# FFN down layer with the hidden activations stationary and the weights moving

### What does this kernel compute?

```python
def _L0_ffn_ref(x, gate_up_packed, gate_up_scales, down_packed, down_scales):
    w_gu = _dequant_fp4(gate_up_packed, gate_up_scales, 128)   # [2I, H]; one scale for each output and 128 inputs
    w_down = _dequant_fp4(down_packed, down_scales, 128)       # [H, I]
    gate_up = jnp.einsum('bsh,oh->bso', x, w_gu)
    gate, up = gate_up[..., :I], gate_up[..., I:]
    h = silu(gate) * up
    y = jnp.einsum('bsi,hi->bsh', h, w_down)
    rms = jnp.sqrt(jnp.mean(y * y, axis=-1, keepdims=True) + 1e-6)
    return y / rms
# x = layernorm(x + attention(x)); x = layernorm(x + expert(x)); x = layernorm(x + ffn(x))
```

### What was edited?

Down is turned round: h is the stationary operand (128 tokens of it at a time), the weights move with 512 columns, and the sum has tokens on partitions, one bank for each half of the tokens. A scale ratio then belongs to a column, so the ratios are stored to a buffer in DRAM and loaded again as rows, the same on all 128 partitions (11 x 512 values). The last two weight tiles are multiplied by their scales and split in hi and lo parts ahead, by GpSimd; they add to the bank with no ratio step between, which also ends the join and the transposes. Gate and up of a tile share a bank: VectorE scales both in one instruction of 512 columns, ScalarE in two of 256. GpSimd makes h_hi (but for the last two tiles) and `x2`. The order is given by `ffn_place`.

```diff
-_tiles = [("dn", at) for at in range(NI)]
+_tiles = [("dn", at) for at in (*range(NI - 2, NI), *range(NI - 2))]
...
+PAIR_BANKS = (0, 1, 2, 3, 6, 7)
 DOWN_BANKS = (4, 5)
-LAST_DOWN_BANKS = (0, 1)
-HALF_O = NK // 2
+SPLIT = 2
+SUMMED = NI - SPLIT
+
+
+def ffn_place(kind, it, n):
+
+    if kind == "down":
+        return 4 * it + 14.5 + 2 * n if it < SUMMED else 60 + 2 * it + n
+    return 4 * it + 3 * n if it > 3 else ((0, 3, 6, 9), (1, 5, 9.2, 13), (2, 7, 11.8, 16.8), (8, 12.2, 16.5, 20.8))[it][n]
 
 
 def ffn_order():
 
-    waiting = []
-    last = len(ffn_groups()) - 1
-    for n, group in enumerate(ffn_groups()):
-        if n < last:
-            rounds = [([(it, k) for it in group], 1) for k in range(NK)]
-        else:
-
-            it, late = group
-            rounds = [([(it, 0)], 1)] + [([(it, k), (late, k - 1)], 1 if k < NK - 2 else 2) for k in range(1, NK - 1)]
-            rounds += [([(late, NK - 2), (it, NK - 1)], 1), ([(late, NK - 1)], 0)]
-        for at, (steps, downs) in enumerate(rounds):
-            for it, k in steps:
-                yield "gate", it, k
-                yield "up", it, k
-
-            for _ in range(downs):
-                if waiting and waiting[0][0] < (n if at > 0 else n - 1):
-                    yield ("down", *waiting.pop(0)[1:])
-        waiting += [(n, it, half) for it in group for half in range(2)]
-    for _, it, half in waiting:
-        yield "down", it, half
+    uses = [("pair", it, k) for it in range(NI) for k in range(NK)] + [("down", it, c) for it in range(NI) for c in range(NO)]
+    return sorted(uses, key=lambda use: ffn_place(*use))
+
+
+def vector_order():
+
+    return sorted(ffn_order(), key=lambda use: ffn_place(*use) + (1.5 if use[0] == "pair" and use[2] == NK - 1 else 0))
...
+    for kind, it, n in ffn_order():
+        if kind == "pair":
+            yield PAIR_BANKS[it % len(PAIR_BANKS)], (kind, it, n)
+        elif it <= SUMMED:
+            yield DOWN_BANKS[n], (kind, it, n)
...
+    sp.wait_ge(s["ratios_set"], 1)
+    sp.dma_start(ratios.rearrange("(c p) -> p c", p=P), m["ratio_cols"][:, GU_COLS:GU_COLS + DN_COLS],
+                 allow_slow_non_contiguous=True).then_inc(s["ratios_stored"], 16)
+    sp.wait_ge(s["ratios_stored"], 16)
+    sp.wait_ge(s["decoded"], 3)
+    core.wait_full(sp, "v", NC - 1)
+    core.wait_full(sp, "y", NC - 1)
+    for n in range(3):
+        first, count = 4 * n, min(4, NI - 4 * n)
+        sp.dma_start(m[f"rows{n}"][:, :, :].rearrange("p i e -> p (i e)"),
+                     ratios[first * E:(first + count) * E].unsqueeze(0).broadcast_to([P, count * E])).then_inc(s["rows_in"], 16)
     for c in range(NO):
...
+def pair_on_vector(it, k):
+
+    return k == 1 and it > 3 or it < 3 and k != 1 or it == 3 and k < 2 or it == NI - 1 and k == 2
...
+    def scale_pair(it, k):
+        wait_full(act, "pair", it, k)
+        for n in range(2):
+            part = bank("pair", it, k)[:, n * OWN:(n + 1) * OWN]
+            step = nc.scalar.activation(part, part, ACT.Copy, scale=ratio(k * GU_TILES + n * NI + it))
+        step.then_inc(s[f"pair{it % len(PAIR_BANKS)}"], 1)
...
+    def split_scaled(n):
+
+        it = SUMMED + n
+        wait_drained(pool, "dn", it)
+        pool.wait_ge(s["rows_in"], 48)
+        nc.gpsimd.tensor_tensor(m["dn_full"][:, n, :], m["dn"][:, it, :].bitcast(F32), scale_row(m, it), ALU.mult)\
+            .then_inc(s["dn_scaled"], 1)
+        pool.wait_ge(s["dn_scaled"], n + 1)
+        nc.gpsimd.tensor_scalar(m["dn"][:, it, :], m["dn_full"][:, n, :], 1.0, None, ALU.mult).then_inc(s["dn_hi_done"], 1)
+        pool.wait_ge(s["dn_hi_done"], n + 1)
+        nc.gpsimd.tensor_tensor(m["dn_lo"][:, n, :], m["dn_full"][:, n, :], m["dn"][:, it, :].bitcast(F32), ALU.subtract)\
+            .then_inc(s["dn_lo_done"], 1)
+
+    def own_x2(c):
+
+        nc.gpsimd.tensor_scalar(m["x2"][:, c, :], m["x1_own"][:, c, :], m["mv"][:, c, 0:1], m["ln"][:, 1, c:c + 1],
+                                ALU.subtract, ALU.mult).then_inc(s["x2_done"], 1)
+
+    pool.wait_ge(s["x2p_done"], NO)
+    split_scaled(0)
     for it in range(NI - 1):
-        pool.wait_ge(s["h_hi_done"], it + 1)
+        pool.wait_ge(s["h_done"], it + 1)
+        if it < SUMMED:
+            if it >= 4:
+                wait_full(pool, "down", it - 4, 1)
+            nc.gpsimd.tensor_scalar(m["h_hi"][:, it % 4, :], m["h"][:, it % 3, :], 1.0, None, ALU.mult).then_inc(s["h_hi_done"], 1)
+            pool.wait_ge(s["h_hi_done"], it + 1)
+        else:
+            pool.wait_ge(s["late_hi_done"], 1)
         nc.gpsimd.tensor_tensor(m["h_lo"][:, it % 4, :], m["h"][:, it % 3, :], m["h_hi"][:, it % 4, :].bitcast(F32),
                                 ALU.subtract).then_inc(s["h_lo_done"], 1)
+        if it == 3:
+            split_scaled(1)
+        elif it in (5, 6):
+            own_x2(it - 5)
...
+    def scale_pair(it, k):
+        wait_full(dve, "pair", it, k)
+        pair = bank("pair", it, k)[:, :].rearrange("p (n t) -> p n t", n=2)
+        col = k * GU_TILES + it
+        nc.vector.tensor_tensor(pair, pair, m["ratio_cols"][:, col:col + NI + 1:NI].unsqueeze(2).broadcast_to([P, 2, OWN]), ALU.mult)\
+            .then_inc(s[f"pair{it % len(PAIR_BANKS)}"], 1)
...
+    def scale_down(it, c):
+
+        wait_full(dve, "down", it, c)
+        sums = bank("down", it, c)[:, :]
+        nc.vector.tensor_tensor(sums, sums, scale_row(m, it), ALU.mult).then_inc(drain("down", it, c), 1)
+
+    dve.wait_ge(s["rows_in"], 48)
+    for kind, it, k in vector_order():
+        if kind == "down" and it < SUMMED:
             scale_down(it, k)
-            if (it, k) == (NI - 3, 0):
-                product(NI - 1)
-                hidden_hi(NI - 1)
-                dve.wait_ge(s["h_hi_done"], NI)
-                nc.vector.tensor_tensor(m["h_lo"][:, (NI - 1) % 4, :], m["h"][:, (NI - 1) % 3, :],
-                                        m["h_hi"][:, (NI - 1) % 4, :].bitcast(F32), ALU.subtract).then_inc(s["last_lo_done"], 1)
-        elif kind == "up" and k < NK - 1 and up_on_vector(it, k):
-            scale_up(it, k)
-        elif kind == "up" and k == NK - 1 and it < NI - 1:
-
+        elif kind == "pair" and k < NK - 1 and pair_on_vector(it, k):
+            scale_pair(it, k)
+        elif kind == "pair" and k == NK - 1:
             product(it)
-            for n, group in enumerate(ffn_groups()):
-                if it == NI - 2 == group[0]:
-                    hidden_hi(it)
-                elif it == group[-1]:
-                    for each in group:
-                        hidden_hi(each)
-                    if 1 <= n < 1 + NO:
-                        own_x2(n - 1)
+            if it >= SUMMED:
+                hidden_hi(it)
+    dve.wait_ge(s["late_hi_done"], SPLIT)
+    nc.vector.tensor_tensor(m["h_lo"][:, (NI - 1) % 4, :], m["h"][:, (NI - 1) % 3, :],
+                            m["h_hi"][:, (NI - 1) % 4, :].bitcast(F32), ALU.subtract).then_inc(s["last_lo_done"], 1)
...
+    def down(it, c):
+
+        bank_of = bank("down", min(it, SUMMED), c)
+        tokens = slice(c * P, (c + 1) * P)
+        hi, lo = m["h_hi"][:, it % 4, tokens], m["h_lo"][:, it % 4, tokens]
+        if it <= SUMMED:
+            filled = start_use(pe, "down", it, c)
+        else:
+            filled = core.full[TURN["down", SUMMED, c][0]]
+        pe.wait_ge(*((s["h_hi_done"], it + 1) if it < SUMMED else (s["late_hi_done"], it - SUMMED + 1)))
+        if it >= SUMMED:
+            pe.wait_ge(s["dn_lo_done"], it - SUMMED + 1)
+        nc.tensor.matmul(bank_of[:, :], hi, m["dn"][:, it, :], start=(it == 0), stop=False, skip_group_check=True)
+        if it >= SUMMED:
+            nc.tensor.matmul(bank_of[:, :], hi, m["dn_lo"][:, it - SUMMED, :], start=False, stop=False, skip_group_check=True)
+        pe.wait_ge(*((s["h_lo_done"], it + 1) if it < NI - 1 else (s["last_lo_done"], 1)))
+        step = nc.tensor.matmul(bank_of[:, :], lo, m["dn"][:, it, :], start=False, stop=True, skip_group_check=True)
+        if it != SUMMED:
+            step.then_inc(filled, 1)
+
+    def start_pair(it, k):
+
+        banks = len(PAIR_BANKS)
+        if k > 0:
+            pe.wait_ge(s[f"pair{it % banks}"], it // banks * (NK - 1) + k)
+        elif it >= banks:
+            pe.wait_ge(s["h_done"], it - banks + 1)
+        else:
+            start_use(pe, "pair", it, k)
+        return core.full[TURN["pair", it, k][0]]
...
+                for n in range(2):
+                    step = nc.tensor.matmul(bank("pair", it, k)[:, n * OWN:(n + 1) * OWN], gu[:, (n * NI + it) * NK + k, 0:2 * P:2],
+                                            part[:, k, :], start=(k == 0 and i == 0 and n == 0), stop=(i == 1), skip_group_check=True)
...
-    down(NI - 1, (0, 1))
-
-    filled = [start_use(pe, f"out{c}", 0) for c in range(NO)]
-    for o in range(NK):
-        pe.wait_ge(s["joined"], o + 1)
-        for c in range(NO):
```

(133 more changed lines are left out.)

18 lines of the change are left out of this document (3 added, 15 removed), and 2 rows, old and new, of the table BANK_OF.

### What does the profiler show before the change?

The page is one execution under the profiler, slowest core; times in us unless marked ns, Lnnn a source line. Parts: engine busy times, 40 slices in busy tenths (PEclk is TensorE's granted clock), DMA queues, the critical chain, the costliest instruction groups (busy, mean ns, idle before and its releaser), DMA issues.

```text
span 168.0 us, 3289 instructions; the slowest of 8 cores (165.2 to 168.0 us)
## 1 busy us (share of the span) xinstructions
PE 137.5 (82%) x1216; PEld 107.3 (64%) x1216; DVE 129.2 (77%) x256; ACT 91.5 (55%) x193; POOL 58.2 (35%) x76
## 2 busy tenths in 40 slices
PE   0449999799999999989968669897499999999800
PEld 0337888678877877667758455464168689888500
DVE  0077099794979999997796997884868899988572
ACT  4165447705211602503596774736579987886851
POOL 1000299948744794080204843200300531231000
PEclk9999999999999999999999999999969999999955
DMA  4999999300069006900000000000000000000003
GB/s 127 242 307 340 417 310 327 142 4 4 0 130 200 19 2 129 216 6 6 0 0 0 0 0 4 0 0 2 0 4 0 0 4 0 0 4 2 0 0 125
DMA packets 13935, 12.90 MB, mean 77 GB/s; under 512 B 12128, under 2 KB 12128, under 8 KB 13152
## 3 DMA queue, kind: packets, MB, share of 16 engines
q1 hardware_dynamic: 13920, 12.70, 28.1%
HBM read 9.29 MB, written 0.52 MB: 58 GB/s over the span
## 4 chain that ended last, share of the span: by engine, by line
PE 44%; DVE 28%; DMA 11%; ACT 7%; POOL 4%; issue 4%; SPq 0%; DVEq 0%; POOLq 0%
PE scores L1645 8%; DMA gu<-values 6%; DMA raw<-in_wq 5%; PE ps L1629 5%; DVE values L858 3%; PE ps L1645 2%; PE ps L1306 2%; PE ps L1313 2%; PE ps L1310 2%; PE scores L1306 2%; PE scores L1563 2%; PE scores L1310 2%; PE scores L1313 2%; PE ps L1501 2%; DVE masked L915 1%
## 5 line engine op out<-in xcount | busy, mean ns | idle before, releaser
L699 POOL TENSOR_TENSOR rot<-qk,tab 128x256 f32<-128x256 f32 x16 | 15.4, 979 | 25.1 <-ACT qk L456 24.8
L800 POOL TENSOR_TENSOR h_lo<-h,h_hi 128x256 fp32r<-128x256 f32 x10 | 7.6, 775 | 27.4 <-DVE h_hi L1202 27.4
L637 ACT ACTIVATE scores<-scores,ratio_cols 128x256 f32<-128x256 f32 x36 | 14.6, 452 | 2.9 <-PE scores L1645 2.6
L1645 PE MATMUL scores<-x2T_hi,gu 128*128 128x256 f16 x64 | 15.6, 284 | 0.0
L1645 PE MATMUL scores<-x2T_lo,gu 128*128 128x256 f16 x64 | 15.5, 282 | 0.0
L822 DVE TENSOR_TENSOR wqkv_lo<-raw,wqkv_hi 128x512 fp32r<-128x512 f32 x12 | 8.9, 806 | 5.9 <-ACT wqkv_hi L439 5.9
L1210 DVE TENSOR_TENSOR ps<-ps,ratio_cols 128x512 f32<-128x512 f32 x16 | 10.7, 692 | 0.5 <-PE ps L1629 0.4
L915 DVE TENSOR_TENSOR masked<-scores,mask 128x512 f32<-128x512 f32 x16 | 9.9, 680 | 0.8 <-PE scores L1383 0.8
L1325 PE MATMUL ps<-wqkv_hi,xT_hi 128*128 128x512 f32 x24 | 10.0, 416 | 0.0
L1629 PE MATMUL ps<-h_hi,dn 128*128 128x256 f32 x40 | 9.6, 322 | 0.4
L456 ACT ACTIVATE qk<-ps 128x512 f32<-128x512 f32 x6 | 3.5, 598 | 11.0 <-PE ps L1328 8.7
(11 more groups left out here) (247 smaller groups left out, 414.1 us busy)
## 6 DMA issues: line engine op xcount, KB each, us to landing
xb<-in_x SPq DMA_DIRECT2D x2, 512.0 KB, 10.2
raw<-in_wq SPq DMA_DIRECT2D x1, 1024.0 KB, 8.9
raw<-in_wk SPq DMA_DIRECT2D x1, 1024.0 KB, 12.0
raw<-in_wv SPq DMA_DIRECT2D x1, 1024.0 KB, 14.4
wo_raw<-in_wo SPq DMA_DIRECT2D x1, 1024.0 KB, 15.7
mask<-in_masks SPq DMA_DIRECT2D x1, 1024.0 KB, 17.9
w<-in_w SPq DMA_DIRECT2D x1, 1024.0 KB, 18.1
gu_words<-in_gu_words SPq DMA_DIRECT2D x1, 704.0 KB, 19.9
```

The costliest lines, as they stand in the source:

```text
L637: nc.scalar.activation(part, part, ACT.Copy, scale=ratio(k * GU_TILES + it + (NI if kind == "up" else 0)))\
L699: nc.gpsimd.tensor_tensor(m["rot"][:, i], heads, turn, ALU.mult).then_inc(s["rot_parts"], 1)
L800: nc.gpsimd.tensor_tensor(m["h_lo"][:, it % 4, :], m["h"][:, it % 3, :], m["h_hi"][:, it % 4, :].bitcast(F32), ALU.subtract).then_inc(s["h ...
L1645: step = nc.tensor.matmul(bank(kind, it, k)[:, 0:OWN], gu[:, (it if kind == "gate" else NI + it) * NK + k, 0:2 * P:2], part[:, k, :], star ...
```

### How fast was the old version?

| | |
|---|---|
| time, median of 3 (lowest to highest) | 170.46 us (170.21 to 170.59) |
| the profiled execution: its own time, span of its slowest core | 170.04 us, 168.0 us |
| spans of the 8 cores | 165.2 to 168.0 us |
| PE, DVE, ACT, POOL busy over the span | 82%, 77%, 55%, 35% |
| 130 to 140 us: PE, DVE, ACT, POOL busy | 9.88, 9.32, 8.78, 3.77 of 10 us |
| 140 to 150 us: the same | 9.88, 9.23, 8.13, 3.06 of 10 us |
| 150 to 156 us: the same | 5.84, 5.33, 4.68, 0.74 of 6 us |
| granted PE clock, 120 to 130 us and 130 to 156 us | 0.83 and 1.00 |

### What was predicted before the run?

TensorE was taken to pace the stage from first gate/up matmul to first square: 30.5 us of matmuls plus 2.4 us of waits start the first square 3.1 us earlier, so 170.46 - 3.1 gives 167.4 us, range 165.5 to 170.2.

### Did it help?

New time over old: 1.1007, so slower.

| | before | after |
|---|---|---|
| time, median (lowest to highest) | 170.50 us (170.21 to 170.59) | 188.81 us (187.29 to 189.88) |
| ratio, 95% interval | | 1.1007 (1.0948 to 1.1067) |
| profiled execution: its time, span of its slowest core | 170.04, 168.0 us | 187.29, 185.5 us |
| spans of the 8 cores | 165.2 to 168.0 us | 174.3 to 185.5 us |
| start of the FFN (first transpose of `x2p` on TensorE), over the 8 cores | 119.8 to 121.9 us | 123.9 to 135.1 us |

The forecast was 167.4 us. The medians lie 18.3 us apart. In the two profiled executions the span of the slowest core grew by 17.5 us, and the larger part of that lies ahead of the FFN, in a stage whose compute the change does not touch: the last core begins its FFN 13.2 us later (135.1 against 121.9 us). The FFN stage itself is 4.8 us longer on that core (42.1 against 37.3 us), and what follows it 0.4 us shorter.

A forecast was written before the change was run, and what follows sets the result against it.

The forecast's parts named there:

- the sum: FFN, first gate/up matmul to first square: 30.5 us of TensorE matmuls plus 2.4 us of waits; first square 3.1 us earlier.
- the loads of the rows (2.9 MB): Loads of the ratio rows: should land in the expert stage, where the DMA engines are idle.
- The wait for GpSimd: FFN after tile 3: h_lo at 0.775 us and a weight split of some 3.5 us make one down tile 0.8 us late.
- its losing case: FFN: GpSimd's h_hi and h_lo late for every tile, 0.6 us on each of 9; 172.5 us, slower given 0.14.
- TensorE's pace: FFN: gate and up unchanged, 48 down matmuls at 0.23 us, 11.0 us; 30.5 us in all, joins and transposes gone.
- the term for the waits: FFN: full-width pairs at the start 1 us, late down tile 0.8 us, last h 0.6 us; together 2.4 us.
- The first of the forecast's two losing cases: FFN: VectorE falls behind on its full-width scale steps, the saving is eaten; 172.5 us, slower given 0.14.

### Why was the prediction wrong?

**The main cause of the outcome stood in no term of the sum: the store of the ratios.** The forecast spoke of the loads of the rows (2.9 MB) and let them land where the DMA engines are idle. They did so, without a visible cost. Ahead of them 5,632 ratios are written to DRAM one by one, 22 KB in 35.1 us. Beside that store, on the slowest core, ScalarE stands for 3.4 us and TensorE for 5.6 us with nothing to wait for that the profile shows, and the last core starts its FFN at 135.1 us instead of 121.9 us: 13.2 of the 17.5 us by which the span of the slowest core grew (168.0 to 185.5 us). With only the layout of the store changed, to 128 runs of 176 bytes, the changed kernel took 175.1 and 175.3 us, not 187.3 and 188.1 us, and that start was 122.8 us. (The ratios then come back in another order, so its output is not the right one; its instructions and sizes are the same.) With only the store added, the old kernel took 182.0 and 183.3 us, not 170.7 us. The step that failed is the assumption that the change acts from the first gate/up matmul on, at 123.8 us: the store, which is issued at 75.6 us, was put at nothing, without a reason, and measured 11 to 13 us.

**How the store does it is shown in part.** What is held up is TensorE or its signals. Its late stand, wherever it has one, comes ahead of the same matmul, the 825th in the record, both in the changed kernel and in the old kernel with the store added: over 2 us on 10 of 16 cores, up to 6.0 and 7.9 us, where the old kernel has 0.1 us. That speaks for the instruction stream, as does the sixth 16 KB packet of the instruction queue: it takes 4.8 to 10.0 us on these 16 cores, against at most 1.9 us before, and the 825th matmul starts 2.9 to 6.5 us behind its end on all of them. But the packet had landed by then, on some cores before TensorE stood still, and no record names the wait, so this stays an inference. The Trainium skill (Runtime: NRT & Kernel Launch, section on instruction fetch mechanics) has each sequencer refill its instructions in 16 KiB blocks by a DMA queue of its own, with a cost that is "mostly hidden". The size agrees with the packets here; in the kernel before TensorE shows no stand at that matmul, and beside this store it does. The earlier waits are of another kind: ScalarE stands for TensorE's semaphores, which come 2.1 to 5.0 us behind the modelled ends of their matmuls in the changed kernel, and 2.1 to 6.8 us with half of the writes, there also on cores whose 16 KB packets took no more than 3.2 us. What holds those back is open.

**The wait for GpSimd was named and priced too low.** The forecast had one late down tile, 0.8 us, from a split of 3.5 us; its losing case was a chain of h_hi and h_lo that is late for every tile. Measured: the split in the middle took 4.2 us and cost 3.0 us of the stage (42.1 us, against 39.1 us with both splits ahead of the loop, where GpSimd had been idle for 4.8 us). TensorE's own wait for it was 1.8 + 0.25 us; behind it the granted clock was 0.83 over ten microseconds and 8 matmuls took 1.57 instead of 0.89 us. Some 1.3 of the 3.0 us are that clock: with the store in runs the wait was the same on all cores, and the two that had the lower clock only at the start had a stage of 40.8 us, against 42.1 us. No term of the forecast had it. h_hi took 0.85 us on GpSimd; on VectorE it took 0.32 us, and moving it back there cut another 1.1 us (39.0 to 37.9 us). Together the two are 4.1 of the 4.8 us by which the stage grew.

**TensorE's pace was right, and was not the whole of the stage.** A 512-column matmul went out every 0.23 us; joins and transposes were gone, and the part behind the first square kept its length (8.3 to 8.4 us, 8.4 to 8.8 us before). From the first transpose of the FFN's input to the first square the old kernel took 37.3 us, and the forecast amounts to 34.2 us (37.3 - 3.1). With the store in runs, both splits ahead of the loop and h_hi back on VectorE it was still 37.9 us. The sum took 2.4 us for all waits and 0.111 us for every gate and up matmul from the first on. In that mended kernel 36.1 us pass from the first gate/up matmul to the first square, for about 29.8 us of matmuls at full pace: the term for the waits measured 6.3 us, not 2.4 us. Some 3.1 us of it lie ahead of the first down matmuls' end, where the first 12 matmuls, at first at the lower clock, took 2.8 us and the three first full-width pairs were waited for. On the one core that began at the full clock the stage was 0.7 us shorter (37.2 against 37.9 us). (The old kernel too began at the lower clock, 8 matmuls in 1.79 us; this row was in hand and its cost was not taken.) The rest are mostly waits of 0.3 to 1.1 us where one tile's step goes from TensorE over ScalarE and VectorE and back.

**VectorE as the limit is not borne out.** The first of the forecast's two losing cases was VectorE falling behind on full-width steps. Its steps cost 0.69 us as forecast. Taking three of them away, with the other repairs in place, left the stage at 37.9 to 38.2 us. Of the last 3.7 us over the forecast 0.7 us are the clock at the start; the rest was not isolated, and by the chains it is the hand-overs, not one engine's load.

### What carries over to other kernels?

Price a DMA by its number of separate writes as well as by its bytes, and look beyond the stage that it serves: a 22 KB store in 4-byte pieces cost 11 to 13 us in engines that have nothing to do with it, in runs of 176 bytes nothing that can be seen. Where a chain has engines standing in "issue" or for "an unknown queue" beside a stretch in which the DMA share is high at 1 or 2 GB/s, look for such a transfer. A wait for "an unknown queue" can be one for TensorE whose signal came long after the modelled end of its matmul. Work moved to an engine "with room" needs a look at when its result is due: 4.2 us of splitting cost 3.0 us in the middle of the stage, and next to nothing in the idle stretch ahead of it.

### What did the runs show of the hardware?

- A store of 5,632 pieces of 4 bytes was in flight for 35.1 us (38.1 us when added to the old kernel), the same bytes in 128 pieces for 1.5 us. The Trainium skill (DMA: Bandwidth & Descriptors, section Rules for kernel authors) advises to coalesce many small transfers; here that is worth 12 to 13 us (187.3 and 188.1 against 175.1 and 175.3 us), lost in engines that do not wait for the transfer.
- Beside such a store, a 16 KB instruction packet took up to 10.0 us, against 0.9 to 2.1 us in the kernels without one. The Trainium skill (DMA: Bandwidth & Descriptors, section Queues, rings and completion order) has each DMA engine take turns between its queues packet by packet. By that rule one would expect a packet of another queue to be held up little; that did not keep these packets quick beside the 4-byte writes.
- Beside it, semaphores of TensorE came up to 6.8 us behind the modelled end of their matmuls, against 0.01 us in the kernel before at the step that was compared (L1436 there).
- The loss goes with the writes, but not in proportion: 2,816 of them cost 7.6 us, 5,632 cost 11.3 and 12.6 us.
- Where the granted clock fell behind a wait of TensorE of 1.8 us, the stage took 41.7 to 42.2 us, where it did not, 40.8 us; where it was full from the start as well, 39.9 us (the eight cores of the kernel with the store in runs).
